# Attention probabilities turned one batch ahead, first state first on SP, opening products on VectorE's constant

## What was changed

`probsT` gets a second buffer, the last batch's values a PSUM bank of their own, and the ranks of the last two batches a bank each. The probabilities of batch b + 1 are turned ahead of the values of batch b; the last batches are reordered on all engines, `first_tile` moves behind, and eight filler transposes ahead of the last rank go. GpSimd stores a batch in the turn of its own choice instead of the next one's. The first state's load goes first on SP's queue, the second and third state's onto ScalarE's queue, and VectorE's opening is reordered. TensorE's first eight products read `mean_of`, which VectorE sets, in place of `ident` from GpSimd, and seven fillers follow instead of five.

```diff
...
         prob_rec = sb("prob_rec", [L, 2])
-        probsT = sb("probsT", [P, SPLIT, L])
+        probsT = sb("probsT", [P, 2, SPLIT, L])
         tok = sb("tok", [L, B, ROW])
...
         probsT_ps = bank[1][:, 0:SPLIT * LG].rearrange("p (t l) -> p t l", l=LG)
-        values_ps = bank[2][0:L, 0:D + NE]
+
+        usual_values_ps, last_values_ps = bank[2][0:L, 0:D + NE], pair[1][0:L, 0:D + NE]
         xnT_ps = bank[3][:, 0:DC * L]
...
         gate_mean_ps = route_bank[:, 0:DC * NE]
-        usual_rank_ps, last_rank_ps = route_bank[0:L, 2 * NE:3 * NE], bank[0][0:L, 0:NE]
+        usual_rank_ps = route_bank[0:L, 2 * NE:3 * NE]
+        late_rank_ps = {B - 2: bank[0][0:L, 0:NE], B - 1: bank[2][0:L, 0:NE]}
         filled_ps = route_bank[:, 3 * NE:4 * NE]
...
-        FIRSTS_ON_ACT = 3
+        X_ON_ACT = (1, 2)
...
         def rank_ps(b):
-            return last_rank_ps if b == B - 1 else usual_rank_ps
+            return late_rank_ps.get(b, usual_rank_ps)
+
+        def values_ps(b):
+            return last_values_ps if b == B - 1 else usual_values_ps
...
+                if b not in X_ON_ACT:
+                    sp.dma_start(x_sb[:, b, :], x[b]).then_inc(x_loaded[b], 16)
                 if b >= 1:
-                    sp.dma_start(x_sb[:, b, :], x[b]).then_inc(x_loaded[b], 16)
-                if b >= FIRSTS_ON_ACT:
                     sp.dma_start(ctx_sb[:, b, 2, 0:D], ctx_in[b, 0:P, :]).then_inc(ctx_loaded[b], 16)
...
             inverse_std1(4, 6)
-
             for b in range(B - 2):
...
                 inverse_std2(b)
-                if b >= 1:
-                    store(b - 1)
                 if b + 6 < B:
                     inverse_std1(b + 6, b + 7)
-
-            store(B - 3)
+                store(b)
             count(B - 2)
...
                 pe.wait_ge(ctx_gate_ready, b + 1)
-                if b >= 1:
+                if 1 <= b < B - 1:
                     pe.wait_ge(x1_ready, b)
...
                 for t in range(SPLIT):
-                    last = pe.matmul(values_ps, probsT[:, t, :], ctx_sb[:, b, t, :],
+                    last = pe.matmul(values_ps(b), probsT[:, b % 2, t, :], ctx_sb[:, b, t, :],
                                      start=(t == 0), stop=(t == SPLIT - 1))
-
-                    if (b, t) in ((B - 2, 1), (B - 1, 0)):
+                    if b == B - 2 and t == 1:
                         rank(b - 1)
...
                     pe.wait_ge(pool_consts, 2)
-                else:
+                elif b < B - 2:
                     pe.wait_ge(pos_ready, b)
+                elif b == B - 1:
+                    pe.wait_ge(x1_ready, B - 1)
+                    pe.wait_ge(logit_ready, B - 1)
                 pe.wait_ge(chosen_ready, b + 1)
...
+
+            pe.wait_ge(mean_of_ready, 1)
+            for room in left_over:
+                pe.matmul(room, mean_of[:], mean_of[:], start=True, stop=True)
             pe.wait_ge(ident_ready, 1)
-
-            for room in left_over:
-                pe.transpose(room, ident[:], ident[:])
             pe.wait_ge(gate_loaded, 16)
-            pe.wait_ge(mean_of_ready, 1)
             pe.matmul(gate_mean_ps, mean_of[:], gate_sb[:].rearrange("p c e -> p (c e)"), start=True, stop=True
                       ).then_inc(gate_mean, 1)
-            keep_busy(5)
+            keep_busy(7)
...
             score(1)
+
+            turn_probs(0)
             for b in range(B - 2):
-                turn_probs(b)
                 score(b + 2)
...
                     turn_xn(b + 3)
+                if b >= 1:
+                    rank(b - 1)
+                turn_probs(b + 1)
                 if b == B - 3:
...
                     pe.transpose(biasT_ps, bias_rows[:], ident[0:NE * (FC + DC), 0:NE * (FC + DC)]).then_inc(bias_turned, 1)
-                    first_tile(0)
                 value(b)
-                if b >= 1:
-                    rank(b - 1)
-
-            turn_probs(B - 2)
+            turn_probs(B - 1)
+            first_tile(0)
+            value(B - 2)
+            value(B - 1)
             first_tile(1)
-            value(B - 2)
-            turn_probs(B - 1)
-            first_tile(2)
-            value(B - 1)
-            for b in range(3, B - 2):
+            rank(B - 2)
+            for b in range(2, 5):
                 first_tile(b)
-            keep_busy(8, bank[1])
             rank(B - 1)
+            pe.wait_ge(pos_ready, B - 2)
             pe.matmul(filled_ps, ones16[:], so_far[:, B - 1, :], start=True, stop=False)
             pe.matmul(filled_ps, ones16[:], chosen[:, B - 1, :], start=False, stop=True).then_inc(filled_ready, 1)
-            for b in range(B - 2, B):
+            for b in range(5, B):
                 first_tile(b)
...
             sc.dma_start(gate_sb[:], gate_w.rearrange("(c p) e -> p c e", p=P)).then_inc(gate_loaded, 16)
-            sc.dma_start(x_sb[:, 0, :], x[0]).then_inc(x_loaded[0], 16)
-            for b in range(FIRSTS_ON_ACT):
-                sc.dma_start(ctx_sb[:, b, 2, 0:D], ctx_in[b, 0:P, :]).then_inc(ctx_loaded[b], 16)
+            sc.dma_start(ctx_sb[:, 0, 2, 0:D], ctx_in[0, 0:P, :]).then_inc(ctx_loaded[0], 16)
+            for b in X_ON_ACT:
+                sc.dma_start(x_sb[:, b, :], x[b]).then_inc(x_loaded[b], 16)
...
                 sc.wait_ge(probs_turned, b + 1)
-                if b >= 1:
-                    sc.wait_ge(valued, b)
-                sc.activation(probsT[:], probsT_ps[:, :, 0:L], ACT.Copy).then_inc(probsT_ready, 1)
+                if b >= 2:
+                    sc.wait_ge(valued, b - 1)
+                sc.activation(probsT[:, b % 2], probsT_ps[:, :, 0:L], ACT.Copy).then_inc(probsT_ready, 1)
                 sc.activation(ctx_sb[:, b, :, D:D + NE], probsT_ps[:, :, L:LG], ACT.Copy).then_inc(ctx_gate_ready, 1)
...
             ctx_back(2)
-            for b in range(B):
-                probs_back(b)
-                if b + 1 < B:
-                    exps(b + 1)
+            probs_back(0)
+            for b in range(B - 2):
+                exps(b + 1)
+                if b >= 1:
+                    centre2(b - 1)
                 if b + 3 < B:
...
                 if b >= 1:
-                    centre2(b - 1)
-                if 1 <= b < B - 1:
                     weigh(b - 1)
-                if b == B - 2:
-                    sc.wait_ge(bias_turned, 1)
-                    sc.activation(biasT[:], biasT_ps, ACT.Copy).then_inc(biasT_ready, 1)
+                probs_back(b + 1)
+            exps(B - 1)
+            probs_back(B - 1)
+            sc.wait_ge(bias_turned, 1)
+            sc.activation(biasT[:], biasT_ps, ACT.Copy).then_inc(biasT_ready, 1)
+            centre2(B - 3)
+            weigh(B - 3)
+            centre2(B - 2)
             position(B - 2)
...
                     dve.wait_ge(shifted_ready, b)
-                dve.scalar_tensor_tensor(out=logit[:], in0=values_ps[:, D:D + NE], scalar=prob_rec[:, b % 2:b % 2 + 1],
+                dve.scalar_tensor_tensor(out=logit[:], in0=values_ps(b)[:, D:D + NE], scalar=prob_rec[:, b % 2:b % 2 + 1],
                                          in1=x_logit[:, b % 3], op0=ALU.mult, op1=ALU.add).then_inc(logit_ready, 1)
-                dve.scalar_tensor_tensor(out=tok[:, b, 0:D], in0=values_ps[:, 0:D], scalar=prob_rec[:, b % 2:b % 2 + 1],
+                dve.scalar_tensor_tensor(out=tok[:, b, 0:D], in0=values_ps(b)[:, 0:D], scalar=prob_rec[:, b % 2:b % 2 + 1],
                                          in1=x_sb[:, b, :], op0=ALU.mult, op1=ALU.add).then_inc(x1_ready, 1)
...
+            dve.memset(mean_of[:], 1.0 / D).then_inc(mean_of_ready, 1)
             dve.memset(power[:], -0.5).then_inc(power_set, 1)
-            dve.memset(mean_of[:], 1.0 / D).then_inc(mean_of_ready, 1)
             dve.memset(probs[:, V:SPLIT * P], 0.0).then_inc(probs_clear, 1)
             statistics(0, 1)
-            normalise(0)
             gate_middle()
             centre_gate(0)
+            centre_gate(1)
+            normalise(0)
+            statistics(1, 2)
             xnT_back(0)
-            statistics(1, 2)
-            centre_gate(1)
             normalise(1)
...
             score_max(0)
+            normalise(2)
             second_ctxT_back()
-            normalise(2)
             statistics(3, 4)
...
             score_max(2)
-            for b in range(B - 1):
+            for b in range(B - 3):
                 state_and_choice(b)
...
                     score_max(b + 3)
-                if 1 <= b < B - 2:
-                    place(b - 1)
                 if b + 6 < B:
                     statistics(b + 6, b + 7)
+                place(b)
                 if b + 5 < B:
                     normalise(b + 5)
-                if 1 <= b < B - 2:
-                    first_slots(b - 1)
-                if b >= B - 3:
-                    place(b)
+                first_slots(b)
+            state_and_choice(B - 3)
+            reciprocal_sum(B - 2)
+            reciprocal_sum(B - 1)
+            place(B - 3)
```

(4 more changed lines are left out.)

## The program it belongs to

```python
xn = layernorm(x)
scores = einsum('bld,bvd->blv', xn, ctx)
x = x + einsum('blv,bvd->bld', softmax(scores), ctx)
h = layernorm(x).reshape(-1, 256)
logits = h @ gate_w
idx = argmax(softmax(logits)); weight = softmax(logits)[idx]
y = sum over e of where(idx == e, weight, 0) * (gelu(h @ w1[e] + b1[e]) @ w2[e] + b2[e])
x = x + y
```

## Baseline

| | us |
|---|---|
| median of 3 runs (115.73 to 116.57) | 116.29 |
| the profiled execution | 116.14 |
| its span in the trace | 114.3 |
| TensorE matmul busy | 104.5 (91%) |
| ScalarE busy | 55.6 (49%) |
| VectorE busy | 49.6 (43%) |
| GpSimd busy | 33.9 (30%) |
| TensorE busy in the first 3 us, 3 to 6, 6 to 9, 9 to 12 | 1.41, 2.44, 2.30, 1.96 |
| TensorE busy from 12 to 36 | 24.00 |
| TensorE busy from 36 to 47, and from 47 to 55 | 10.38, 7.50 |
| TensorE busy from 55 to the end at 114.3 | 54.45 |

### One profiled run, no edit

How to read it: one execution, slowest core, us unless ns; L and a number is a source line. 1 busy time by engine, 2 the same in 40 slices (tenths; PEclk the granted TensorE clock), 3 DMA queues, 4 the chain that set the end, 5 groups by cost and what they waited for, 6 DMA issues and landing times.

```text
span 114.3 us, 2389 instructions
## 1 busy us (share of the span) xinstructions
PE 104.5 (91%) x704; PEld 91.7 (80%) x704; DVE 49.6 (43%) x239; ACT 55.6 (49%) x187; POOL 33.9 (30%) x76
## 2 busy tenths in 40 slices
PE   4878899999999999998999999999999999999930
PEld 4656577687778768897999799999999999998810
DVE  0268769898866777103772800502303204000220
ACT  0423687889885936471170735607114654219200
POOL 7227732357644466600000030110300301103252
PEclk9999999999999999999999999999999999999999
DMA  1999999999999993226999999999910100100001
GB/s 15 295 324 311 400 300 296 376 368 379 381 389 375 397 354 99 68 72 179 232 354 391 385 389 372 395 372 388 318 46 0 54 0 0 37 0 27 24 34 53
DMA packets 17651, 26.43 MB, mean 231 GB/s; under 512 B 1432, under 2 KB 14853, under 8 KB 17376
## 3 DMA queue, kind: packets, MB, share of 16 engines
q1 hardware_dynamic: 15984, 23.82, 61.0%
q0 software_dynamic: 816, 1.85, 4.5%
q10 hardware_dynamic: 832, 0.52, 1.7%
HBM read 23.14 MB, written 3.31 MB: 231 GB/s over the span
## 4 chain that ended last, share of the span: by engine, by line
PE 70%; DMA 9%; DVE 6%; POOL 6%; issue 4%; POOLq 1%; ACTq 0%; SPq 0%; ACT 0%; DVEq 0%
PE pair L652 23%; PE bank L704 9%; PE bank L675 8%; PE bank L543 7%; PE pair L704 6%; PE pair L521 5%; PE bank L521 3%; DMA rows<-token_table 3%; DMA x_sb<-in_x_dram 3%; PE pair L496 3%; POOL token_table L366 3%; DMA token_table<-tok,pos_i 2%; PE bank L533 2%; PE bank L506 2%; PE bank L630 2%
## 5 line engine op out<-in xcount | busy, mean ns | idle before, releaser
L652 PE MATMUL pair<-xsT,w_sb 128*128 128x128 f32 (+1 forms) x256 | 31.2, 280 | 0.3 <-DVE xsT L1095 0.2
L652 PEld LDWEIGHTS pair<-xsT,w_sb 128*128 128x128 f32 x256 | 30.5, 191 | 0.8 <-issue 0.6
L897 ACT ACTIVATE actT<-pair,biasT 128x144 f32<-128x144 f32 x64 | 19.3, 386 | 24.0 <-PE pair L652 13.4
L427 POOL DMA_INDIRECT out_dram<-res,rows x8 | 7.8, 978 | 54.6 <-DVE res L1135 44.5
L1121 DVE COPY xsT<-bank 128x256 f32<-128x256 f32 x7 | 3.0, 424 | 24.9 <-PE bank L630 24.9
L543 PE MATMUL bank<-ctx_sb,probsT 128*112 128x264 f32 x48 | 12.5, 391 | 0.3 <-ACT ctx_sb L835 0.3
L675 PE MATMUL bank<-actT,w_sb 128*128 128x144 f32 x96 | 12.4, 286 | 0.0
L675 PEld LDWEIGHTS bank<-actT,w_sb 128*128 128x128 f32 x96 | 12.0, 190 | 0.0
L704 PE MATMUL bank<-w_sb,actT 128*128 128x256 f32 x48 | 10.9, 379 | 0.0
L366 POOL DMA_INDIRECT token_table<-tok,pos_i x8 | 8.1, 1010 | 7.7 <-issue 2.8
L908 ACT ACTIVATE yT_extra<-bank,biasT 128x16 f32<-128x16 f32 x16 | 4.9, 312 | 11.2 <-PE bank L675 10.1
(11 more groups left out here) (154 smaller groups left out, 160.0 us busy)
## 6 DMA issues: line engine op xcount, KB each, us to landing
w_sb<-in_L_ffn_w_dram SPq DMA_DIRECT2D x16, 1024.0 KB, 11.8
ctx_sb<-in_ctx_dram SPq DMA_DIRECT2D x8, 256.0 KB, 5.2
token_table<-rows SPq DMA_DIRECT2D x1, 1170.0 KB, 8.1
rows<-token_table SPq DMA_DIRECT2D x9, 130.0 KB, 2.6
b_rows<-in_L_ffn_b_dram SPq DMA_DIRECT2D x1, 1024.0 KB, 7.1
x_sb<-in_x_dram SPq DMA_DIRECT2D x7, 112.0 KB, 5.3
ctx_sb<-in_ctx_dram SPq DMA_DIRECT2D x5, 128.0 KB, 4.9
ctx_sb<-in_ctx_dram ACTq DMA_DIRECT2D x3, 128.0 KB, 4.8
```

The lines of the kernel that those rows point to most:

```text
L427: pool.indirect_dma_start(out=out_rows, in_=res[:, slot, :], in_offset=None, out_offset=bass.IndirectOffsetOnAxis(ap=rows[:, rows_of, TOKE ...
L652: last = pe.matmul(hid_bank[k][:, at:at + n], w1_sb[:, slot, c, bass.ts(f, P)], xsT[:, j % 2, c, 0:n], start=(c == 0), stop=(c == DC - 1))
L897: last = sc.activation(actT[:, place, f, :], hid_bank[k][:, at:at + TILE], ACT.Gelu, bias=biasT[:, bass.ds(e * FC + f, 1)], scale=1.0)
```

## Measured

Run time went down by 1.1%.

The changed kernel took 115.25 us (median of four, 113.96 to 115.39) against 116.43 us for the kernel before on the same chip: a ratio of 0.9891, with a 95% interval of 0.9843 to 0.9939. It is faster by 1.2 us (by the interval, 0.7 to 1.8), less than half of what was forecast. The ratios in this document leave out runs more than 1.5% above the fastest of the same kernel; the medians count all runs.

A forecast was written before the change was run, and what follows sets the result against it. The prediction took TensorE to bound the kernel, busy for nearly the whole span from 12 us on. Savings of 0.7 us (opening) and 1.9 us (end of attention) summed to 2.6, so 116.29 became 113.7 us, range 112.4 to 115.4.

The forecast's parts named there:

- all work after the extra rows: After TensorE takes the extra rows at 54.11 us: everything is dense TensorE work and shifts as a whole.
- the tail: End of attention: last value product about 1.9 us earlier, from probabilities turned early and a bank for the last values.
- The opening: TensorE's waits of 0.61 and 1.04 us for normalised states: 0.7 us saved, a little under half of both.
- the products on the constant and two more fillers: Start of TensorE's work: they lie in the wait for the first data and cost nothing.
- the product at 41.11: End of attention: taken as the start of the last value product, running 1.12 us.
- the store at 45.56: After routing at the end of attention: taken as the last store.
- The last store: End of routing: comes forward with the last value product, about 1.9 us.
- the loads behind the store: Row loads releasing TensorE at 54.11 after a 0.50 us wait: come forward with the store, about 1.9 us.
- The strongest way to the other side: Attention batches: rank and earlier place stall engines, adding 3.6 us, for 117.3 us; chance of slower by over 1%: 0.08.

## Looking back

### Why the prediction was wrong

The forecast was 113.7 us, 2.6 us less; measured were 115.25, 1.2 less. The direction was right.

**The main cause of the small gain.** The forecast said that all work after the extra rows (those of each expert's tile of 144 beyond the first 128) is dense on TensorE and shifts as a whole. That step failed. TensorE reached the extra rows 1.54 us earlier (52.57 for 54.11) but came to the fourth expert's rows only 0.73 us earlier (62.95 for 63.68), after a new wait of 0.81 us. VectorE adds the second layer's biases ahead of preparing those rows, and the load of these biases is queued on SP behind the last store and nine row loads; the store moved by only 0.39 us, and the additions, which wait for the load, by 0.73 (61.29 for 62.02). Shown by runs: with VectorE's three additions put behind the fourth expert's rows, and nothing else, the changed kernel took 113.83 us and the kernel before, with the same move, 115.82. The change is then worth 1.99 us in place of 1.2; what is still missing of the 2.6 lies in the tail, told of below. In the traces of these two no wait stands at the fourth expert's rows, and the lead of 2.26 us at the extra rows is still 2.26 us behind the fourth expert's, where it had shrunk from 1.54 to 0.73. So the bias load held back 0.8 us of the change, by the wait in the one trace of the changed kernel. The medians say the same, but each of the two gains is uncertain by 0.6 to 0.7 us (an estimate from their intervals), and the size varies: in a trace of the changed kernel with only ScalarE's weights moved the load landed 1.0 us quicker and there was no wait.

The trace of the kernel before did not show this as a wait of TensorE, since there the two paths met within 0.02 us. But it showed VectorE waiting 2.54 us for the bias load ahead of those additions, and a forecast that follows TensorE alone passes over that line.

**The opening, put at 0.7 us.** Measured 0.86 in the two profiled executions (second scores at 11.35 for 12.21). That the two sizes are so near is in part luck: in three more traces with the same opening the second scores began at 10.46 to 11.02, in two more with the opening of before at 12.48 and 12.52, so 0.7 was too small rather than too large. It was also said that the products on the constant and two more fillers lie in the wait for the first data and cost nothing. They do not all lie in that wait. The eight products on the constant are sixteen instructions in the trace, each as long as one of the eight turns of the identity before, 0.21 us. They and seven fillers held TensorE until 6.51, and in three more traces until 5.73 to 6.34, without a wait for the contexts; with the identity and five fillers put back, TensorE waited for the contexts and had them at 5.16 and 5.57 in two traces. What that costs in time is not shown: the ratio to the kernel before was 0.9848 with the identity put back and 0.9891 without, and the intervals overlap. In one of those two traces TensorE came to its full rate only during the first scores, told of at the end.

**The tail, put at 1.9 us for the last value product and the same for the last store.** Both were too large. The last value product ended at 40.85 for 42.23, 1.38 us, of which the opening gave 0.86; the tail itself brought about 0.5. Two new waits stand in that stretch: 0.33 us before the fifth batch's rank, which in the last turn of the loop has no other batch's turning ahead of it, and 0.77 us for the last batch's exponentials, which hang on the copy of the batch before. Letting that copy go ahead of the weights took 0.1 us off the wait, no more. Two rows were also misread: the product at 41.11 was the later part of one that began at 40.37, and the store at 45.56 was the last but one; the last was at 46.82.

**The last store.** It moved by 0.39 us, though the last batch's choice began 0.83 us earlier (41.50 for 42.33). VectorE makes the choices of the last two batches one after the other, and the first of them began no earlier than before (39.61 for 39.50). The place of the seventh batch now stands behind both, at 43.03, where it was made at 41.29 before; ScalarE's position and centring, the weights behind them and both last stores follow it. This is read from the chain of waits; no run changed that order. That the loads behind the store came as much earlier as the store did not hold either: the extra rows were ready 1.54 us earlier, their loads having landed quicker, and no run shows why.

**The strongest way to the other side**, a stall of 0.6 us in each of six batches, did not come. From one batch's scores to the next the loop takes 3.89 us in both traces.

### What to carry to other kernels

When two paths meet without a wait, the critical engine's rows show neither as a limit. Before counting a gain on one of them through to the end, follow the other from its last release, here a store, through every transfer queued behind it, and look for the idle time of the engine that feeds the critical one: here VectorE's 2.54 us. Work on an in-order engine that waits for a late transfer belongs behind the work that the critical engine needs, if that does not depend on it: moving three additions brought 1.4 us in the changed kernel (115.25 to 113.83) and 0.6 in the one before, though part of the 1.4 may be the opening, which was ahead in that trace. Moving the load itself brought 0.5 us in the changed kernel, where the last store then took 3.85 us to land and the wait stood at another place. And where executions of one kernel differ by a microsecond, the median of four settles little by itself; the rows of several traces, read at the step in question, settle more.

### What the runs showed of the hardware

The opening differs from execution to execution where nothing in the program differs up to there. The seven fillers behind the products on the constant took 1.73 us in the trace of the changed kernel and 0.96 us in the trace with the bias load moved; the second scores began at 11.35 and 10.46, and at 11.02 and 10.80 in two more traces. A product of 128 columns takes 0.21 us at first and 0.11 later. We read this as the lower and the upper of the engine's two levels (1.2 and 2.4 GHz), although the column of granted clock reads 1.00 in both stretches: the rise is read from the length of the instructions alone. The Trainium skill, "TensorE: Matmul & The Clock Gate", Part 1, says that the number of slow products at the start varies from run to run of the same kernel; the traces agree (the seven fillers took 1.73, 0.96, 1.52 and 1.28 us in four traces with the same opening). With the identity the half rate lasted into the first scores in two of five traces, 2.67 and 1.71 us for 1.52; before it rose TensorE had done turns and idled 0.63 and 0.72 us for the context.

A large load under way can go with a longer landing of a small store, and need not. In the changed kernel the last store landed in 3.85 us with 1 MB of biases in flight for 3.2 us of them, and in 2.57 us without. In the kernel before, with the same load in flight for the first 1.4 us, it landed in 2.59, and in 2.60 without. The Trainium skill, "DMA: Bandwidth & Descriptors", "Queues, rings and completion order", says that each DMA engine takes turns between the queues that have work; the longer landing agrees with that, though no run here shows the turns themselves.
